# The order of the loads in layer 0, and the first maxima products issued twice

## What was changed

In layer 0 the sync engine issues the columns of batch i+1 ahead of the rows of batch i. The second part of layer 0's weights comes in three parts, behind the rows of batches 3, 4 and 5, and layer 1's weights behind the last rows. In the maxima of a layer's first batch each product is issued twice, into the same bank with the same operands; only the second one signals.

```diff
+THIRDS0 = {3 + i: slice(SCORE0 + i * (W0[1] - SCORE0) // 3, SCORE0 + (i + 1) * (W0[1] - SCORE0) // 3) for i in range(3)}
...
-            for i in range(2):
-                load0_context(Batch(i))
-                load0_rows(Batch(i))
-            for i in range(2, NB):
-                load0_context(Batch(i))
-                load0_rows(Batch(i))
-                if i == 4:
-                    sp.dma_start(wa[:, SCORE0:W0[1]], w0[:, SCORE0:]).then_inc(weights_loaded[0], 16)
-                elif i == 6:
-                    sp.dma_start(wb[:, 0:W1[1]], w1).then_inc(weights_loaded[1], 16)
+            load0_context(Batch(0))
+            for i in range(NB):
+                if i < NB - 1:
+                    load0_context(Batch(i + 1))
+                load0_rows(Batch(i))
+                if i in THIRDS0:
+                    part = THIRDS0[i]
+                    sp.dma_start(wa[:, part], w0[:, part]).then_inc(weights_loaded[0], 16)
+            sp.dma_start(wb[:, 0:W1[1]], w1).then_inc(weights_loaded[1], 16)
             sp.dma_start(ropek[:], rope).then_inc(small_loaded, 16)
...
-                pe.wait_ge(weights_loaded[0], 16)
+                pe.wait_ge(weights_loaded[0], 16 * len(THIRDS0))
...
-                mm(ps[:, ring(r), 0:NC], rows, kh[n.parity][dims, chunk * NC:(chunk + 1) * NC], start=True, stop=True).then_inc(m_sum, 1)
+                for _ in range(2 if whole else 1):
+                    last = mm(ps[:, ring(r), 0:NC], rows, kh[n.parity][dims, chunk * NC:(chunk + 1) * NC], start=True, stop=True)
+                last.then_inc(m_sum, 1)
...
-            pool.wait_ge(weights_loaded[0], 16)
+            pool.wait_ge(weights_loaded[0], 16 * len(THIRDS0))
```

## The computation

```python
# layer 0
q = layernorm(x) @ Wq
k, v = ctx @ Wk, ctx @ Wv
evidence = softmax(q @ k.T * 128 ** -0.5) @ v
combined = concat([layernorm(x), evidence, cond])
x = x + gate(combined) * (experts(combined) @ out_w + out_b)
# layers 1 to 3, the cross-attention, for each of 16 heads of 8 features
scores = q_h @ k_h.T / sqrt(8)          # 56 x 1500 for each batch and head
out_h = softmax(scores, axis=-1) @ v_h
```

## Where the time went without the edit

| | before |
|---|---|
| time, median of 3 | 996.75 us |
| profiled execution, its own time | 997.6 us |
| its span | 995.8 us |
| TensorE busy | 842.1 us (85%) |
| VectorE busy | 579.9 us (58%) |
| ScalarE busy | 455.9 us (46%) |
| GpSimd busy | 474.5 us (48%) |
| column loads on the chain that ended last | 5% of the span |
| VectorE's maxima on that chain | 17% of the span |

### One profiled run, no edit

How to read it: one execution, slowest core, us unless ns; L and a number is a source line. 1 busy time by engine, 2 the same in 40 slices (tenths; PEclk the granted TensorE clock), 3 DMA queues, 4 the chain that set the end, 5 groups by cost and what they waited for, 6 DMA issues and landing times.

```text
span 995.8 us, 22621 instructions
## 1 busy us (share of the span) xinstructions
PE 842.1 (85%) x9699; PEld 517.0 (52%) x9699; DVE 579.9 (58%) x1081; ACT 455.9 (46%) x630; POOL 474.5 (48%) x337
## 2 busy tenths in 40 slices
PE   4665379797799999998898999999879689999996
PEld 1343254453266666664542666666545246666663
DVE  1532257656777777641657776665354666676642
ACT  1221123260255555564542666666455246666662
POOL 3313250565647777730335365662524337788500
PEclk9775679899699999999996999999999979999997
DMA  5443730100202222260202034226320113342300
GB/s 166 112 135 122 225 132 0 27 22 12 66 2 79 80 79 49 51 200 32 48 1 77 22 96 119 50 48 237 126 47 1 47 63 110 110 118 64 72 2 10
DMA packets 33276, 76.18 MB, mean 76 GB/s; under 512 B 5688, under 2 KB 18072, under 8 KB 32536
## 3 DMA queue, kind: packets, MB, share of 16 engines
q1 hardware_dynamic: 33176, 74.73, 26.1%
HBM read 46.78 MB, written 0.28 MB: 47 GB/s over the span
## 4 chain that ended last, share of the span: by engine, by line
PE 58%; DVE 27%; DMA 5%; ACT 3%; SPq 3%; issue 2%; POOL 2%; DVEq 0%; POOLq 0%
DVE partmax L1346 17%; PE ps L760 10%; PE ps L432 6%; PE ps L749 6%; DMA ctx<-in_ctxT 5%; PE ps L434 4%; PE ps L433 4%; PE ps L717 4%; PE ps L764 3%; PE ps L777 2%; PE ps L542 2%; PE ps L868 1%; PE ps L724 1%; PE ps L468 1%; PE ps L594 1%
## 5 line engine op out<-in xcount | busy, mean ns | idle before, releaser
L1346 DVE TENSOR_REDUCE partmax<-ps 128x1 f32<-128x500 f32 x504 | 305.8, 672 | 92.5 <-PE ps L717 92.4
L1048 ACT ACTIVATE probT<-ps 125x896 f32<-125x896 f32 x288 | 249.1, 915 | 171.5 <-PE ps L749 171.3
L717 PE MATMUL ps<-kh,qsh 64*128 64x500 f16 (+1 forms) x504 | 152.0, 408 | 13.1 <-DVE partmax L1346 12.4
L749 PE MATMUL ps<-qdst,kst 97*125 97x224 f16 x1152 | 138.9, 264 | 3.8 <-issue 3.5
L749 PEld LDWEIGHTS ps<-qdst,kst 97*125 97x125 f16 x1152 | 122.3, 139 | 24.4 <-issue 9.6
L760 PE MATMUL ps<-probT,val 125*32 125x168 f32 x2304 | 128.8, 312 | 0.3
L717 PEld LDWEIGHTS ps<-kh,qsh 64*128 64x128 f16 (+1 forms) x504 | 38.1, 94 | 94.4 <-DVE partmax L1346 55.8
L764 PE MATMUL ps<-probT,val 125*32 125x56 f32 x2304 | 85.4, 213 | 0.0
L764 PEld LDWEIGHTS ps<-probT,val 125*32 125x32 f32 x2304 | 78.1, 110 | 6.8
L1574 POOL TENSOR_TENSOR qsl<-mask,ql 128x896 f16<-128x896 f16 x24 | 45.8, 1908 | 65.8 <-ACT probT L987 65.8
L1521 POOL TENSOR_TENSOR kh<-krot 128x500 f16<-128x500 f32 x24 | 29.9, 1245 | 96.0 <-DVE krot L1340 96.0
(11 more groups left out here) (274 smaller groups left out, 1438.7 us busy)
## 6 DMA issues: line engine op xcount, KB each, us to landing
ctx<-in_ctxT SPq DMA_DIRECT2D x32, 750.0 KB, 5.5
kst<-kh SPq DMA_DIRECT2D x192, 93.8 KB, 2.2
kst<-kl SPq DMA_DIRECT2D x96, 93.8 KB, 2.2
val<-in_ctxN SPq DMA_DIRECT2D x8, 750.0 KB
ropek<-context_rstd SPq DMA_DIRECT2D x8, 750.0 KB, 6.6
wb<-in_w SPq DMA_DIRECT2D x1, 2053.5 KB, 16.0
wa<-in_w SPq DMA_DIRECT2D x1, 1932.0 KB, 15.8
wb<-in_w SPq DMA_DIRECT2D x1, 1611.5 KB, 7.0
```

The source lines that it names most:

```text
L717: mm(ps[:, ring(r), 0:NC], rows, kh[n.parity][dims, chunk * NC:(chunk + 1) * NC], start=True, stop=True).then_inc(m_sum, 1)
L749: last = mm(ps[0:KP, 2 * (kt % 2) + j // 2, (j % 2) * GQ:(j % 2 + 1) * GQ], kst[e][:, j, kt * KP:(kt + 1) * KP], qdst[e][:, j, :, :].rearr ...
L1048: A(probT[:, kt % PTS, :].rearrange("p (s c) -> p s c", s=2), ps[0:KP, 2 * (kt % 2):2 * (kt % 2) + 2, 0:2 * GQ], ACT.Exp, scale=SCALE).the ...
L1346: nc.vector.tensor_reduce(partmax[:, u * CH + chunk:u * CH + chunk + 1], ps[:, 8 - RING + r % RING, 0:NC], AX.X, ALU.max).then_inc(m_read, 1)
```

## Forecast, written ahead of the run

The prediction took layer 0 to be bound by a loop between the sync engine's queue and the data. From 996.75 us it took 26 for layer 0 and 4 for the doubled products, giving 966 us, range 954 to 980.

## Measured

The edit saved 3.5% of the run time.

| | before | after |
|---|---|---|
| time, median | 998.78 us (4 runs, 991.79 to 1012.7) | 962.01 us (4 runs, 961.06 to 965.72) |
| ratio of the runs | | 0.9648, 95% interval 0.9613 to 0.9683 |
| profiled execution, its own time | 997.6 us | 961.93 us |
| its span | 995.8 us | 960.1 us |
| last weighing of layer 0 ends | 138.05 us | 105.41 us |

The ratio leaves out slow runs, as the one of 1012.7 us.

What follows compares the result with a forecast made beforehand.

Steps and rivals of the forecast that it cites:

- the two sources: Layer 0's new load order, about 26 us off, and the doubled products of the first maxima, about 4 us over three layers.
- the wait in the queue: Layer 0, sync engine: column load of batch i+2 stands behind row load of i+1, which waits for weighing of i-1.
- Two terms: Forecast savings: about 26 us in layer 0 from the loads, about 4 us over three layers from the doubled products.
- one statement about what would bound the rounds: Layer 0 after the change: the larger of transfers, at most 12.5 us a batch, and TensorE's own round, 11 us.
- The rival, that the weight blocks were the cause: Layer 0, weights moved in the old order: 15 us or more off, ratio below 0.985; no chance was given.
- layer 0 term: Layer 0's last weighing ends at 112 us against 138, which takes about 26 us off.
- the length of a round: Layer 0, one batch: about 15 us before the change, 11 to 11.5 us expected after it.
- at most 12.5 us a batch: Layer 0: upper size of the transfer stream, one of two limits expected to remain after the reordering.
- The second part of the weights: no block in the line any more: Layer 0: these weights no longer sit as one block of 6 us before a column load.
- The gain stays.: Rest of layer 0: products and VectorE work start when the last weighing ends, so the 26 us are kept.
- The doubled products: First maxima: clock stays or returns, 1 to 2.5 us gained a layer, less slow products; about 4 us over three layers.
- The way to the other side: Transfers already limit layer 0, gain about 0; half-clock doubled products cost 16 us: 1012 us. Slower by over 1%: 0.02.

## Review

### Why the prediction was right

966 us was forecast (954 to 980) and 962 us measured, as a ratio 0.9648. The direction, the two sources and the wait in the queue were right. Two terms were too small, and one statement about what would bound the rounds was wrong. That the total still came within 4 us is in part luck: the two terms were together about 10 us short, and 4.5 us were lost in a stretch that no term spoke of (from layer 2's last maxima to layer 3's first, 113.7 us in the profile before and 118.2 after).

- **The main cause of the gain is the order of the loads.** The forecast said that the column load of a batch stood behind a row load, and that behind a weighing, so that weighing, transfer, split and scores lay in one line. In the traces the queue's row loads waited 34.3 us for weighings before the change and 8.3 us after it. With the order changed alone, and the weights left in place, the last weighing of layer 0 ends at 108.6 us in place of 138.05, and the kernel takes 0.9735 of its time (0.9663 to 0.9808). With the weights moved alone it is 0.9946 (0.9907 to 0.9984). The rival, that the weight blocks were the cause, needed a ratio below 0.985 there.
- **Size of the layer 0 term: 26 us forecast, 32.6 measured.** The step that failed is the length of a round. The forecast took the rounds to be 11 to 11.5 us, set by TensorE's own work of 11 us priced at half-clock durations (transposes 2.71, weighing 2.84, products 0.42). They came out as (105.4 - 32.9) / 7 = 10.4 us, and not as seven alike. Three were far shorter than TensorE's supposed 11 us (6.9, 6.9 and 8.0): in the first two the data were there, and at a clock of 1.00 the transposes took 1.46, the weighing 1.56 and a product 0.21. The four between them took 12.0 to 13.4 us, in which TensorE waited for work that hung on loads, at a clock of 0.65 from 63 to 92 us. The short rounds gave more than the long ones cost.
- **What bounds the rounds now is the transfers.** The forecast gave them "at most 12.5 us a batch" and put TensorE beside them as the likely limit. With half of the rows of six batches left out of the load, and the engines' work unchanged, the last weighing came 14.9 us earlier (90.5 us); with the weight thirds moved behind the rows, 3.4 us earlier (102.0). A use of the rows was left out of the forecast: VectorE's statistics of a batch's rows stand ahead of the next batch's maximum, and VectorE waited 33.0 us for row loads in the changed kernel.
- **The second part of the weights: no block in the line any more.** True, but worth less than it looked: the new places save 7.8 us of layer 0 in the old order and 2.0 us in the new one, where they compete for a stream that is full anyway.
- **"The gain stays."** In the profile of the changed kernel it does: 129.3 us from the last weighing to layer 1's first maxima, 129.2 before. It need not: with the loads changed alone the same stretch took 135.8 us at a mean clock of 0.85 for 0.91, and with the thirds behind all rows 136.4 us, in part for half-clock products and in part for VectorE instructions that took 6.0 us in place of 2.8.
- **The doubled products: about 4 us forecast, about 6 measured** (the kernel before with them alone: 0.9941, 0.9904 to 0.9978, an interval of about 2 to 10 us). The mechanism was right: VectorE paces the maxima of layers 2 and 3 with 12.39 us for 21 reductions in either kernel, the second issue fits into its rhythm, and the clock stays at 1.00. In layer 1 the clock falls first and comes back within the stage, and the slow products cost 0.6 us (13.0 us for 12.4). Directly behind the maxima 1.1, 1.0 and 2.0 us are gained in layers 1, 2 and 3, 4.1 together, as forecast. The forecast missed 3.1 to 3.6 us more at the very end, where layer 3's feed-forward products ran at full clock (3.27 us for eight) and not at half (6.07). This went with the doubling in eight profiles out of eight, but no run shows how a stage that lies 150 us earlier reaches that far. It stays open.
- **The way to the other side** (transfers already the limit, and the clock at 0.50 through the doubled products, 1012 us) had one half in it that was nearly true: transfers are the limit, but only once the order is right. Before, the DMA engines were busy 0.51 of the time from 33 to 138 us, and after, 0.60 from 33 to 105; while a row load is under way alone the share is 0.37. The other half did not come: at a clock of 0.73 to 0.84 the doubled products cost 0.6 us in layer 1, and in layers 2 and 3 the clock was 1.00.

### What to carry to other kernels

In a queue that issues in program order, ask of every load which wait stands ahead of it that it does not need itself; putting the load with the earlier condition first was worth about 27 us here, without one instruction less. When several small limits lie close together, do not take an engine's durations from a trace in which it was starved as its floor: TensorE's round, 11 us at half-clock durations, took 6.9 us where its data were there. Where VectorE sets the pace and TensorE idles at half clock, a repeated product can be free (12.39 us for 21 reductions either way) and bring the clock back for the work behind it.

### What the runs showed of the hardware

- A row load (125 partitions, 12 pieces of 512 B in each) ran at about 96 GB/s with the DMA engines 0.37 busy; while columns and weights (128 partitions, long pieces) were under way it was 251 GB/s at 0.85. The Trainium skill, DMA: Bandwidth & Descriptors, in the section on why a DMA increments its semaphore by 16, says that a transfer is spread over the largest number of engines up to 16 that divides the slowest dimension on both of its sides. For 125 partitions that is an estimate of 5 engines and a share of 5/16 = 0.31; the trace's 0.37 is near it and somewhat above. No run loaded the rows over another number of partitions, so whether that would be faster was not tried.
- The sync engine can be held by an issue itself: a weight third of 0.66 MB took 9.8 to 11.7 us to issue behind a row load, 2.3 to 5.5 us behind half of one, and loads into an idle queue took 0.3 to 0.5 us.
- How much of a sparse stretch TensorE spends at half clock differs between kernels: with the same 562 products, the stretch behind layer 0's last weighing took 129.2 us at a mean clock of 0.91 in the kernel before and 135.8 us at 0.85 with the loads changed alone. Repeated runs spread by 5 us in the changed kernel (961.06 to 965.72) and by 13 us in the one before (993.92 to 1007.31, nineteen runs on one chip).
